# Constant rows cleared on the chip, the narrow blocks of the fourth attention regrouped, and up-projection weights padded to 100 rows, in a two-layer transformer kernel

## What was changed

There are three parts. In the first attention, the zero rows of the two stacks come from two DVE memsets and two ACT copies of zeros over whole ranges of partitions, in place of four of the seven DMAs; the three DMAs of ones and minus ones remain and wait for the clearing. The load of x is cut in two, and the first layernorm no longer waits for the weights. In attention_strips, the narrow blocks (0, 1 and 2) get places of their own in the second tile pT, their weighing and projection move some units into the next group, the widest block's queries go to a free part of pT and are loaded earlier. In the third attention's projection, the up-projection weights have 100 rows, of which the added ones are zero, and read all 100 rows of the latent.

```diff
-STACK_CONSTANTS = 7
+STACK_CONSTANTS = 3
+
+
+def clear_stack(nc, x, rows):
+
+    n = rows.shape[0]
+    zeros = x[P - n:P, 0:GROUP_BLOCKS, :].rearrange("p k d -> p (k d)")
+    words = rows.rearrange("p s j t -> p (s j t)").bitcast(F32).rearrange("p (a t) -> p a t", t=GROUP)
+    return nc.scalar.activation(words, zeros.unsqueeze(1).broadcast_to([n, words.shape[1], GROUP]), ACT.Copy)
 
 
 def fill_stacks(sp, D, qs, ks, ready):
 
-    for dst, name in ((qs[51:54], "minus_ones"), (ks[48:51], "ones"), (ks[MAX_ROWS:MAX_ROWS + 3], "ones"),
-                      (qs[54:MAX_ROWS], "zeros"), (qs[MAX_ROWS + 3:], "zeros"), (ks[54:MAX_ROWS], "zeros"), (ks[MAX_ROWS + 3:], "zeros")):
+    for dst, name in ((qs[51:54], "minus_ones"), (ks[48:51], "ones"), (ks[MAX_ROWS:MAX_ROWS + 3], "ones")):
         rows = dst.shape[0]
...
             load_l0_ffn(sp, D, C)
+            sp.wait_ge(cleared, 1)
             fill_stacks(sp, D, qs, ks, filled)
...
                 dve.sem_inc(sent[par], 16 * SENDS)
+            layernorm(0, 0)
             dve.wait_ge(w_in, 16 * NW)
-            layernorm(0, 0)
             with dve.Fori(0, BATCH) as b:
                 for par in (0, 1):
                     g = b * 2 + par
+                    if par:
+                        dve.wait_ge(C["x_rest"], 16)
                     layernorm(g + 1, 1 - par)
...
         @block.scalar
         def _(act):
+            clear_stack(nc, x, ks[64:P]).then_inc(cleared, 1)
             act.wait_ge(w_in, 16 * NW)
...
+    def turned(r):
+
+        return {2: (1, 0), 1: (1, 3 * HG * P), 0: (1, 5 * HG * P)}.get(block_of(r), (1 - block_of(r) % 2, 0))
+
+    def turned_free(r):
+
+        return r - {7: 3, 6: 1, 1: 2, 0: 5}.get(block_of(r), 1)
+
+    def next_group(r):
+
+        return FIRST[r + block_of(r) + 1]
+
+    def weigh_steps(r):
+
+        if block_of(r) <= 2:
+            at, steps = {2: (0, 3), 1: (3, 2), 0: (5, 2)}[block_of(r)]
+            return next_group(r) + at, steps
+        return FIRST[r + 1] + 3, FIRST[r + 2] - FIRST[r + 1] - 1
+
+    def out_step(r):
+        first, steps = weigh_steps(r)
+        return first + steps - 1
+
+    def project_step(r):
+        if 1 <= block_of(r) <= 3:
+            return next_group(r) + {3: 3, 2: 5, 1: 7}[block_of(r)]
+        return FIRST[r + 3] + 2 if r + 1 < ROUNDS else N + 8
...
+        q7 = pT[1][:, 6 * HG * P:7 * HG * P].rearrange("p (h q) -> p h q", q=P)
...
-                if r >= 2:
-                    sp.wait_ge(s_done, FIRST[r - 1])
+                slot = block_of(r) % 2
+                if block_of(r) == U - 1:
+                    if r >= U:
+                        sp.wait_ge(pv_done, r - U + 2)
+                    dst, done = q7, q7_in
+                else:
+                    before = {6: 2, 5: 4}.get(block_of(r), 2)
+                    if r >= U or block_of(r) < 5:
+                        sp.wait_ge(s_done, FIRST[r - before + 1])
+                    dst, done = qs[:, slot], q_in[slot]
...
-                if r + 2 < ROUNDS:
+                if r + 2 < ROUNDS and block_of(r + 2) != U - 1:
                     load_queries(r + 2)
+                if u == 3 and r + 4 < ROUNDS:
+                    load_queries(r + 4)
...
-                rows = pT[r % 2][:, 0:HG * width(r)].rearrange("p (h w) -> p h w", w=width(r))
+                tile, c = turned(r)
+                rows = pT[tile][:, c:c + HG * width(r)].rearrange("p (h w) -> p h w", w=width(r))
...
-                    if n == FIRST[r + 3] + 2:
+                    if n == project_step(r):
                         project(r)
                 for r in range(ROUNDS):
-                    first, units = FIRST[r + 1] + 2, FIRST[r + 2] - FIRST[r + 1]
-                    if units > 1:
-                        first, units = first + 1, units - 1
+                    first, units = weigh_steps(r)
...
-                    if n == FIRST[r + 2] + 1:
+                    if n == out_step(r):
...
-                    dve.wait_ge(pv_done, r - 1)
-                nc.vector.transpose(pT[r % 2][:, i * width(r):(i + heads) * width(r)], sg[:, n % RING, 0:heads * width(r)]).then_inc(t_done, 1)
+                    dve.wait_ge(pv_done, turned_free(r))
+                tile, c = turned(r)
+                nc.vector.transpose(pT[tile][:, c + i * width(r):c + (i + heads) * width(r)], sg[:, n % RING, 0:heads * width(r)]).then_inc(t_done, 1)
...
-        wuq, wuk, wuv = (sb(n, [64, P]) for n in ("wuq", "wuk", "wuv"))
+
+        wuq, wuk, wuv = (sb(n, [L, P]) for n in ("wuq", "wuk", "wuv"))
...
-                    nc.tensor.matmul(pQ[:], wuq[:], lat[0:64, :], start=True, stop=True).then_inc(done["q"], 1)
+                    nc.tensor.matmul(pQ[:], wuq[:], lat[:], start=True, stop=True).then_inc(done["q"], 1)
                     pe.wait_ge(rest["k"], g + 1)
-                    nc.tensor.matmul(pK[:], wuk[:], lat[0:64, :], start=True, stop=True).then_inc(done["k"], 1)
+                    nc.tensor.matmul(pK[:], wuk[:], lat[:], start=True, stop=True).then_inc(done["k"], 1)
                     pe.wait_ge(v_ready, g + 1)
                     for k in range(GROUP_BLOCKS):
-                        ins = nc.tensor.matmul(pV[:, k * P:(k + 1) * P], lat[0:64, k * P:(k + 1) * P], wuv[:], start=True, stop=True)
+                        ins = nc.tensor.matmul(pV[:, k * P:(k + 1) * P], lat[:, k * P:(k + 1) * P], wuv[:], start=True, stop=True)
...
-            def _(sp):
-                sp.dma_start(ident[:], D["identity"]).then_inc(loaded, 16)
-                sp.dma_start(ident16[:], D["identity16"]).then_inc(loaded, 16)
-                sp.dma_start(flip[:], D["flip"]).then_inc(loaded, 16)
-                sp.dma_start(x[:, GROUP_BLOCKS:GROUP_BLOCKS + BLOCKS, :],
-                             D["x"].rearrange("(b p) d -> p b d", p=P)).then_inc(loaded, 16)
-                sp.wait_ge(loaded, 66)
-
-            @block.vector
-            def _(dve):
-                nc.vector.memset(x[:, 0:GROUP_BLOCKS, :], 0.0)
-                nc.vector.memset(x[:, GROUP_BLOCKS + BLOCKS:, :], 0.0).then_inc(loaded, 1)
-                nc.vector.memset(mhalf[:], -0.5).then_inc(loaded, 1)
+        C["x_rest"] = ctx.enter_context(nc.semaphore("x_rest"))
+
+        def first(qs, ks):
+
+            with nc.Block() as block:
+                @block.sync
+                def _(sp):
+                    rows = D["x"].rearrange("(b p) d -> p b d", p=P)
+                    sp.dma_start(x[:, GROUP_BLOCKS:3 * GROUP_BLOCKS, :], rows[:, 0:2 * GROUP_BLOCKS, :]).then_inc(loaded, 16)
+                    sp.dma_start(ident[:], D["identity"]).then_inc(loaded, 16)
+                    sp.dma_start(ident16[:], D["identity16"]).then_inc(loaded, 16)
+                    sp.dma_start(flip[:], D["flip"]).then_inc(loaded, 16)
+                    sp.dma_start(x[:, 3 * GROUP_BLOCKS:GROUP_BLOCKS + BLOCKS, :], rows[:, 2 * GROUP_BLOCKS:, :]).then_inc(C["x_rest"], 16)
+                    sp.wait_ge(loaded, 66)
+
+                @block.scalar
+                def _(act):
+                    act.wait_ge(padded, 1)
+                    clear_stack(nc, x, ks[32:64])
+
+                @block.vector
+                def _(dve):
+                    nc.vector.memset(x[:, 0:GROUP_BLOCKS, :], 0.0).then_inc(padded, 1)
+                    nc.vector.memset(x[:, GROUP_BLOCKS + BLOCKS:, :], 0.0).then_inc(loaded, 1)
+                    nc.vector.memset(mhalf[:], -0.5).then_inc(loaded, 1)
+                    nc.vector.memset(qs[32:64], 0.0)
+                    nc.vector.memset(qs[64:P], 0.0)
...
-        "L1_attn_a_W_UQ": np.concatenate([a["L1_attn_a_W_UQ"], zero32]),
-        **{f"L1_attn_a_{n}": np.concatenate([zero32, a[f"L1_attn_a_{n}"]]) for n in ("W_UK", "W_UV")},
+        "L1_attn_a_W_UQ": np.concatenate([a["L1_attn_a_W_UQ"], zero32, zero36]),
+        **{f"L1_attn_a_{n}": np.concatenate([zero32, a[f"L1_attn_a_{n}"], zero36]) for n in ("W_UK", "W_UV")},
```

More of the change, by code:

```diff
@@ L1403, in _, with l0_attn_a @@
                     add_table(n)
-def l0_attn_a(nc, D, x, C, tag, out=None):
+def l0_attn_a(nc, D, x, C, tag, first, out=None):
     with ExitStack() as ctx:
@@ L1422, in l0_attn_a @@
             qs, ks = (inner.enter_context(nc.sbuf_tensor(f"{tag}_{n}", [P, STACKS, 4, SEQ], BF16)) for n in ("qs", "ks"))
+            first(qs, ks)
             l0a_project(nc, D, x, C, f"{tag}p", h0, v_all, pooled, qd, kd, qm, km, qs, ks)
@@ L1468, in l0a_project @@
         src = {"q": pQ, "k": pK, "m": f["m"]}
-        w_in, zeroed, filled = sem("weights_in"), sem("zeroed"), sem("filled")
+        w_in, zeroed, filled, cleared = sem("weights_in"), sem("zeroed"), sem("filled"), sem("cleared")
         ln_step, ln_ve, ln_rough = sem("ln_step"), sem("ln_ve"), sem("ln_rough")
@@ L2297, in attention_strips @@
     FIRST = [UNITS.index((r, 0)) for r in range(ROUNDS)] + [N + k for k in range(4)]
+    END = N + 9
     def paired(r):
@@ L2332, in attention_strips @@
```

(41 more changed lines are left out.)

## The program it belongs to

```python
x = x + L0_attn_a(layernorm(x))   # causal, 16 heads, scores from a table by distance and from q k
x = x + L0_ffn(layernorm(x))
x = x + L0_attn_b(layernorm(x))
x = x + L0_ffn(layernorm(x))
x = x + L1_attn_a(layernorm(x))   # causal, 16 heads of 8, latent projections, rotary part
x = x + L1_ffn(layernorm(x))
x = x + L1_attn_b(layernorm(x))   # causal, 16 heads of 64, one shared key and value head, bias by distance
x = x + L1_ffn(layernorm(x))
```

```python
c_q, c_kv = x @ W_DQ, x @ W_DKV
Qc, Kc, V = c_q @ W_UQ, c_kv @ W_UK, c_kv @ W_UV
Qr, Kr = rope(c_q @ W_QR), rope(x @ W_KR)
```

## Where the time went without the edit

| what | before |
|---|---|
| median of 3 runs | 3611.9 us (3611.07 to 3620.83) |
| profiled execution, own time | 3624.34 us |
| profiled execution, span | 3622.6 us |
| PE busy | 3095.8 us (85%) |
| DVE busy | 2363.0 us (65%) |
| ACT busy | 1838.2 us (51%) |
| GpSimd busy | 945.5 us (26%) |
| mean granted TensorE clock | 0.909 |

### Profiler output for the unedited kernel

One profiled execution on the slowest core, in us unless ns is written; L12 is line 12 of the kernel. 1 busy time (PEld: TensorE's weight loads), 2 busy tenths in 40 slices (PEclk: granted clock), 3 DMA queues, 4 the chain that ended last, 5 costly groups with the idle time before them and its releaser, 6 DMA issues. The chain is left out here.

```text
span 3622.6 us, 67291 instructions
## 1 busy us (share of the span) xinstructions
PE 3095.8 (85%) x25109; PEld 1695.5 (47%) x25109; DVE 2363.0 (65%) x5080; ACT 1838.2 (51%) x3304; POOL 945.5 (26%) x655
## 2 busy tenths in 40 slices
PE   2487999984769999797599978999899999999899
PEld 1223444432347555573222225775355555555676
DVE  2557888872855555564599963225889898889222
ACT  1222666662246233363289962443566666666344
POOL 0004999993100223000000000000222323222100
PEclk8676999997979899896589987999899999999999
DMA  3402333321042000132522210005634334332000
GB/s 82 157 28 66 109 113 114 110 71 35 10 146 94 1 1 1 48 126 77 159 57 69 64 49 19 1 1 181 131 94 104 100 95 104 91 90 73 21 10 12
DMA packets 215996, 264.12 MB, mean 73 GB/s; under 512 B 45243, under 2 KB 164503, under 8 KB 213356
## 3 DMA queue, kind: packets, MB, share of 16 engines
q1 hardware_dynamic: 215709, 260.27, 24.2%
HBM read 204.15 MB, written 56.55 MB: 72 GB/s over the span
## 5 line engine op out<-in xcount | busy, mean ns | idle before, releaser
L1182 POOL TENSOR_TENSOR l0aa_e<-l0aa_e,l0aa_et 128x1024 f32<-128x1024 f32 (+1 forms) x288 | 512.0, 1817 | 46.9 <-ACT l0aa_e L1325 46.9
L2535 ACT ACTIVATE l1ba_sg<-l1ba_sg,l1ba_mn 128x128 f32<-128x128 f32 (+7 forms) x512 | 394.6, 775 | 194.2 <-DVE l1ba_mn L2587 193.1
L2596 DVE STREAM_TRANSPOSE l1ba_pT<-l1ba_sg 128x1024 f32<-128x1024 f32 (+3 forms) x344 | 367.2, 1067 | 42.9 <-PE l1ba_pO L2495 33.0
L2587 DVE CUSTOM_DVE_ANT_0 l1ba_sg<-l1ba_pS,l1ba_tab 128x128 f32<-128x128 f32 (+7 forms) x512 | 368.2, 743 | 34.9 <-PE l1ba_pS L2475 23.1
L1353 DVE TENSOR_REDUCE l0aa_low<-l0aa_pP 128x8 f32<-128x1024 f32 x288 | 343.3, 1220 | 69.9 <-PE l0aa_pP L1206 65.8
L319 PEld LDWEIGHTS f_pY<-l_w,f_hT 128*128 128x128 f32 x2048 | 268.3, 192 | 123.5 <-issue 118.6
L2495 PE MATMUL l1ba_pO<-l1ba_pT,l1ba_v 32*64 32x256 f32 x9216 | 314.3, 387 | 4.6 <-ACT l1ba_y L2550 4.6
L2952 ACT ACTIVATE l1aa_e<-l1aa_e 128x1536 f32<-128x1536 f32 x192 | 284.4, 1483 | 49.1 <-DVE l1aa_e L2993 28.2
L2475 PE MATMUL l1ba_pS<-l1b_k,l1ba_qs 64*128 64x384 f32 (+3 forms) x1024 | 256.6, 581 | 52.1 <-DVE l1ba_mn L2587 38.1
L2423 POOL TENSOR_TENSOR l1ba_co<-l1ba_co,l1ba_rb 128x1024 f32<-128x1024 f32 x64 | 151.4, 2365 | 563.4 <-ACT l1ba_co L2543 492.5
L282 ACT ACTIVATE f_hT<-f_pH,l_b 128x512 f32<-128x512 f32 x256 | 173.9, 687 | 237.4 <-PE f_pH L311 237.2
(11 more groups left out here) (401 smaller groups left out, 5047.4 us busy)
## 6 DMA issues: line engine op xcount, KB each, us to landing
f_wB<-l0f_weights SPq DMA_DIRECT2D x16, 2048.0 KB, 7.1
l1ba_rb<-l1b_rdd SPq DMA_DIRECT2D x64, 512.0 KB
l0aa_et<-l0a_table SPq DMA_DIRECT2D x16, 1536.0 KB, 7.6
l1b_qd<-l1bp_part SPq DMA_DIRECT2D x64, 256.0 KB, 2.3
l1ba_qs<-l1b_qd SPq DMA_DIRECT2D x64, 256.0 KB
l0aa_et<-l0a_table SPq DMA_DIRECT2D x16, 512.0 KB, 8.1
l1ba_tab<-l1b_table SPq DMA_DIRECT2D x32, 256.0 KB, 5.3
l1ba_qs<-l1b_qd SPq DMA_DIRECT2D x64, 128.0 KB
```

What stands on the lines that cost most here:

```text
L1182: nc.gpsimd.tensor_tensor(es, es, t, ALU.mult).then_inc(multiplied, heads)
L2535: nc.scalar.activation(row, row, ACT.Exp, bias=mn[:, r % 2, i + k:i + k + 1], scale=-1.0, accum_out=den[:, r % 2, i + k:i + k + 1]).then_i ...
L2587: nc.vector.tensor_tensor_reduce(row, scores, bias, 1.0, 3e38, ALU.add, ALU.min, mn[:, r % 2, h:h + 1]).then_inc(m_done, 1)
L2596: nc.vector.transpose(pT[r % 2][:, i * width(r):(i + heads) * width(r)], sg[:, n % RING, 0:heads * width(r)]).then_inc(t_done, 1)
```

## On the chip

The kernel now needs 2.5% less time.

The kernel with the change took 3529.56 us (median of 4 runs, 3516.62 to 3538.38), and the kernel before, over the runs beside it, 3616.36 us. The ratio is 0.9751, with a 95% interval of 0.9723 to 0.9778: faster by 2.5%, some 90 us (3616.36 * 0.0249).

What follows compares the result with a forecast made beforehand. It took the sync queue's zero fills to limit the first projection, DVE the strips, and PE at clock 0.50 the third projection. Savings of 48 + 18 + 12 = 78 us gave 3534 us, range 3508 to 3566 us.

Steps and rivals of the forecast that it cites:

- The zero fills, 48 us saved: First projection: with the zero fills off the sync queue, ACT's 55.90 us wait for the first group's sends mostly goes; 48 us.
- The backlog of weights and the rest of x: First projection: feed-forward weights and the rest of x stay on the sync queue and should cost a few us.
- The memsets that clear the stacks: Kernel start: 5.8 us per stack range if done word by word, 11.6 us together, about as long as the first loads.
- The prediction's slower case: Memsets by 2-byte element delay the start 12 us, loads hold the third group, narrow blocks block PE; 3625 us, chance 0.02.
- The earlier layernorm, 3 us: Start of the first projection: the layernorm placed earlier gives some 3 us.
- The strips, 18 us of 47: attention_strips: later weighing and earlier queries attack DVE's waits of 31.7 and 15.2 us; PE nearly full, so 18 us counted.
- The padding, even odds of 24 us, counted as 12: Third projection: more rows may raise the clock, a group from 14.5 to perhaps 11.5 us, up to 24 us for eight.

## Afterwards

### Why the prediction was right, and where its terms were off

The main cause of the 90 us is that the DMAs which filled two stacks with zeros stood in the sync queue ahead of the first results of the first projection. The projection goes through groups of 512 tokens, and its third group needs the buffers of the first, so all engines stood still for 42.5 us. Two of the four fills, those of 29 rows, went at some 25 GB/s with the 16 DMA engines busy 7% of the time on the mean; by that rate and their size (an estimate) they held the queue for some 28 us each, most of the time that it was held. With the zeros written by DVE and ACT the third group began at 56.84 us in place of 107.13 us. With the four DMAs put back in place of the memsets and copies, and all else as changed, the dead stretch was back (44.80 us), the next stage began 44.7 us later, and the ratio to the kernel before rose from 0.9751 to 0.9843.

The prediction was 3534 us, with a range of 3508 to 3566 us; measured were 3529.56 us. The large terms had the right mechanism, one small term did not come at all. Point by point:

- **The zero fills, 48 us saved.** The stage ended 50.9 us earlier, and the mechanism is shown. Counted from its first layernorm output it took 153.3 us before and 100.3 us after; of these 53.0 us the later start took 2.1 back. Inside the term three guesses were off. The backlog of weights and the rest of x was to cost a few us; it cost nothing, the third group waits for PE. The memsets that clear the stacks were put at 5.8 us each, from 0.48 us for 512 words, and took 5.18 us. But they were taken to last about as long as the first loads, and that step failed: with the load of x divided those end early, and in the kernel with the DMAs put back, which has nothing to clear, the weights are asked for at 6.32 us in place of 15.24 us. The Trainium skill, in "VectorE: DVE Perf Modes", section "Zero memsets can be issued as uint32 (trn2)", says that a memset takes one cycle per element whatever the type and that zeros in bf16 can be written as half as many 4-byte words. The trace agrees: the bf16 stack is cleared as 6144 uint32 elements in 5.18 us, 0.84 ns each. The prediction's slower case, in which the memsets went by 2-byte element and took 23 us in all, is ruled out. Its time of 3625 us does not follow from its terms either: 12 us for the start and 24 us for eight groups, put onto 3611.9 us, give 3648 us, and 3636 us with the 12 us counted for the padding.
- **The earlier layernorm, 3 us.** This step failed. The first layernorm no longer waits for the weights by itself, but it also waits for two semaphores that PE raises behind its own wait for the weights, and in both profiles PE's sequencer released it (21.72 us with the change). What gained at the start was the divided load, about 6 us, and the clearing more than took it back: the first layernorm output is 2.1 us later than before (25.1 against 23.0 us).
- **The strips, 18 us of 47.** This is the second part of the fourth attention, whose narrow blocks got places of their own. Two waits of DVE were to fall together. The size was right, 18.3 us by the means of eight profiles, but only half of the reason, so the size is luck in part. The wait for a free transposed tile went from 33.0 to 5.4 us. The wait for scores, which was to fall too, went from 23.1 to 29.1 us, and the waits for ACT and GpSimd grew by 8.8 us (7.8 to 11.7 and 0.7 to 5.6): PE does the same work, now elsewhere, and about half of the 27.6 us was handed on in this pair of profiles. By the means of all eight, three with the old layout and five with the new, 28.0 us were freed and 10.5 us handed on, and the 17.5 us left are close to the 18.3. With the old strips put back alone the wait for the tile was 33.9 us again and the stage 798.5 us.
- **The padding, even odds of 24 us, counted as 12.** The third attention's up-projection weights got zero rows, 100 rows in place of 64. The higher clock came, and the size lies between: the five profiles of that projection with 100 rows are 93.5 to 98.5 us long (mean 95.8), the three with 64 or 68 rows 110.8, 117.1 and 111.6 us (mean 113.2), a difference of 17 us. Padding alone shortened the stage from 110.8 to 98.5 us. Nothing was removed; what changed is the granted clock, 0.54 to 0.78 over several groups. Why the added rows raise it stays open.
- **What the sum had no term for.** The untouched attention behind the third projection was 8.1 us shorter in the first pair of profiles (336.3 to 328.2 us). With the up-projections back at 64 rows, with the strips put back and with the DMAs put back it was as short (329.4, 328.5 and 329.4 us), so no part of the change makes it. The clock rose some 31 us after its first matmul before and some 15 us after it in the kernel after. With 68 rows it took 333.9 us, so it differs from profile to profile.

So the sum 48 + 18 + 12 = 78 us was 12 us short of the measured 90, with the first term 3 us and the third 5 us too small; the rest is of the size by which untouched stages differ from one execution to the next. That the forecast time was within 5 us is luck in part: it was counted from 3611.9 us, and the kernel before took 3616.36 us in the runs beside. The parts undone one at a time (the DMAs, the old strips, the 64 rows) cost 33, 19 and 15 us by the ratios (0.9843, 0.9804 and 0.9792 against 0.9751), 67 us together. Their intervals are 12 to 14 us on either side and that of the whole change 10 us; the last two overlap with it, so that for these the lengths of the stages are the evidence, not the times.

### What to carry to other kernels

A constant fill that nobody needs soon can still set the pace, if it stands in a DMA queue ahead of results whose buffers are awaited: look for a stretch in which no engine works and for an issue that takes tens of us, and move the fill to an engine that is idle, or behind the sends. Read the DMA share in that stretch too: here a share of 0.07 marked the two transfers that held the queue longest, and another cut of the same rows would have been worth a run. When a wait is taken out, read what else the same instruction waits for, and who raises that. And when only one of an engine's waits is freed in a stage that is nearly full, do not count all of it: here 10.5 of 28.0 us came back as other waits, and more than half in one pair of profiles.

### What the runs showed of the hardware

**The clock and the rows.** The third attention's projection, with the same number of matmuls, was granted 0.54 and 0.50 in the two profiles with 64 rows (PE busy 74.35 and 75.78 of 90 us), 0.54 in the one with 68 rows (73.78 of 90) and 0.78 in the kernel after with 100 rows (51.13 of 75), that is, the lower level of 1.2 GHz nearly always with 64 and 68 rows, and the upper of 2.4 GHz more than half of the time with 100. PE was busy for a larger share of the time in the runs at the lower level, where its matmuls also take longer. The added rows of the weights were zero, so the results are the same. The Trainium skill, in "TensorE: Matmul & The Clock Gate", section "What's actually happening", says that the clock is set by how busy the engine has recently been. Here the measurement decides that busy time alone does not settle it. Rows are not all of it either: in the first attention's table stage, whose matmuls have 3 rows, the full clock was granted while PE was busy all the time.

**Untouched stages in two lengths.** From that table stage's first matmul to the first attention's first weighing the kernels took 149.7, 149.5, 149.7 and 149.7 us in four of the eight profiles, and 138.6, 138.6, 138.0 and 137.9 us in the others. Kernels that are alike up to there stand on both sides: the kernel before (149.7) and that with the padding alone (138.0), the whole change (149.5) and that with the old strips (138.6). Two stretches in the profile of the kernel with the padding alone, one of the short ones:

```profile
190.00:205.00 15.00, 9.66 (x15) 3.14 (x15) 6.40 (x22) 4.77 (x6) 0.00 (x0) 0.56 0.36 117
205.00:220.00 15.00, 15.00 (x34) 4.51 (x32) 9.80 (x8) 3.82 (x4) 0.00 (x0) 1.00 0.15 51
```

and in the kernel before, whose stage begins at the same time (176.3 us):

```profile
190.00:205.00 15.00, 9.57 (x13) 3.28 (x14) 6.45 (x23) 4.77 (x6) 0.00 (x0) 0.50 0.36 118
205.00:220.00 15.00, 15.00 (x17) 3.87 (x17) 4.90 (x4) 2.11 (x2) 0.00 (x0) 0.50 0.15 50
```

The clock rises before 205 us in the one and after 220 us in the other, where 17 matmuls are done in that stretch in place of 34. This is the 11.7 us that stood beside the padding's own gain in the pair of profiles, and one reason why a ratio here is only good to some 10 us. What decides when it rises stays open.

**A fill that goes as if on one DMA engine.** Of the four DMAs that filled the stacks with zeros two write 42 rows, 1008 KB each, and two write 29 rows, 696 KB each; they were issued in the order 42 and 29 rows of the one stack, then 42 and 29 rows of the other. Three stretches of the kernel before:

```profile
38.00:56.00 18.00, 11.21 (x38) 4.83 (x37) 14.44 (x51) 6.81 (x14) 3.24 (x4) 0.81 0.07 24
59.00:63.00 4.00, 0.45 (x5) 0.26 (x3) 0.00 (x0) 0.00 (x0) 0.00 (x0) 0.94 0.74 152
66.00:90.00 24.00, 0.00 (x0) 0.00 (x0) 0.00 (x0) 0.00 (x0) 0.00 (x0) 0.50 0.07 25
```

Twice the DMA share is 0.07 with 24 to 25 GB/s, about a sixteenth, that is, as if one of the 16 engines worked; between them it is 0.74 with 152 GB/s. By order and size the slow stretches are the fills of 29 rows and the quick one is the second fill of 42 rows. At 25 GB/s 696 KB take 28.5 us, an estimate from these rows, so the two fills of 29 rows make some 57 us. With only the second stack's two fills put back there is one such stretch, and its share and rate are the same:

```profile
42.00:56.00 14.00, 8.53 (x31) 3.98 (x32) 11.25 (x45) 5.54 (x12) 2.63 (x3) 0.83 0.07 24
```

With no fill the stretch with the first sends has a share of 0.52 and 167 GB/s:

```profile
40.00:60.00 20.00, 15.38 (x56) 7.45 (x56) 15.52 (x52) 8.21 (x17) 3.24 (x4) 0.83 0.52 167
```

So it is not the amount of zeros alone that held the queue. Why 29 rows go so slowly and 42 do not is not shown, and whether the same zeros cut into other DMAs would have been enough, without any memset, was not run.
